# Cross-attention on one core: the work of the opening in another order

**Profile.** How to read it: one execution, slowest core, us unless ns; L and a number is a source line. 1 busy time by engine, 2 the same in 40 slices (tenths; PEclk the granted TensorE clock), 3 DMA queues, 4 the chain that set the end, 5 groups by cost and what they waited for, 6 DMA issues and landing times.

```text
span 380.6 us, 16925 instructions
## 1 busy us (share of the span) xinstructions
PE 355.5 (93%) x6736; PEld 249.0 (65%) x6736; DVE 234.6 (62%) x768; ACT 300.3 (79%) x397; POOL 6.1 (2%) x21
## 2 busy tenths in 40 slices
PE   7989999199999999999999999999999999799991
PEld 4666676057676767767676767676776767477660
DVE  5745966139395766759393948577584939378202
ACT  1545678258888888888889889889889889689990
POOL 4010000000000000000000000000000000000000
PEclk9988999689999999999999999999999999999997
DMA  6660918817557464638374564737373846336100
GB/s 208 239 207 27 342 73 310 260 45 249 155 184 212 160 201 144 215 102 294 86 272 127 212 184 158 232 129 209 130 258 85 300 101 235 93 127 195 11 3 8
DMA packets 40378, 64.55 MB, mean 170 GB/s; under 512 B 28064, under 2 KB 29344, under 8 KB 40352
## 3 DMA queue, kind: packets, MB, share of 16 engines
q1 hardware_dynamic: 39632, 63.28, 51.6%
q10 hardware_dynamic: 720, 0.89, 0.7%
HBM read 13.73 MB, written 0.82 MB: 38 GB/s over the span
## 4 chain that ended last, share of the span: by engine, by line
PE 82%; DVE 7%; DMA 4%; issue 3%; SPq 1%; ACT 1%; ACTq 0%; DVEq 0%
PE psum L583 31%; PE psum L568 25%; PE psum L506 12%; PE psum L515 11%; DMA query_rep<-late_low 2%; DMA bq_sb<-in_bq 2%; SPq L363 1%; DVE values L839 1%; DVE v_biased L829 1%; ACT probs L478 1%; PE psum L535 1%; DVE k_low L810 1%; DVE k_raw L786 1%; DVE query_bd L858 1%; PE psum L660 1%
## 5 line engine op out<-in xcount | busy, mean ns | idle before, releaser
L478 ACT ACTIVATE probs<-psum 121x800 f32<-121x800 f32 x384 | 293.0, 841 | 60.6 <-PE psum L568 60.6
L583 PE MATMUL psum<-probs,values 121*32 121x200 f32 x3072 | 155.7, 336 | 0.0
L583 PEld LDWEIGHTS psum<-probs,values 121*32 121x32 f32 x3072 | 96.8, 111 | 43.8 <-issue 19.8
L568 PEld LDWEIGHTS psum<-query_bd,k_parts 64*121 64x121 f32 x1536 | 92.5, 182 | 45.7 <-issue 39.3
L568 PE MATMUL psum<-query_bd,k_parts 64*121 64x200 f32 x1536 | 116.9, 282 | 1.2 <-ACT probs L478 0.8
L786 DVE TENSOR_SCALAR_CACHE_REDUCE k_raw<-psum,bk_sb 128x361 f32<-128x361 f32 (+2 forms) x63 | 37.6, 598 | 83.8 <-PE psum L506 83.8
L506 PE MATMUL psum<-keyT,wk_mixed 128*32 128x361 f32 (+2 forms) x504 | 53.3, 499 | 12.0 <-DVE k_raw L786 10.9
L515 PE MATMUL psum<-wv_sb,keyT 128*32 128x129 f32 (+1 forms) x1536 | 54.7, 277 | 0.0
L839 DVE TENSOR_SCALAR values<-v_biased,keep 121x128 f32<-121x128 f32 x192 | 43.1, 283 | 6.3
L515 PEld LDWEIGHTS psum<-wv_sb,keyT 128*32 128x32 f32 (+1 forms) x1536 | 38.0, 108 | 7.2 <-issue 0.6
L829 DVE TENSOR_TENSOR v_biased<-psum,bv_sb 121x384 f32<-121x384 f32 x64 | 35.1, 548 | 0.0
(11 more groups left out here) (70 smaller groups left out, 73.7 us busy)
## 6 DMA issues: line engine op xcount, KB each, us to landing
k_parts<-k_high SPq DMA_DIRECT2D x30, 722.0 KB, 4.6
k_parts<-k_low SPq DMA_DIRECT2D x30, 722.0 KB, 5.4
keyT<-in_ctxT SPq DMA_DIRECT2D x15, 722.0 KB, 4.3
query_rep<-late_high SPq DMA_DIRECT2D x2, 600.0 KB, 7.7
query_rep<-late_low SPq DMA_DIRECT2D x2, 600.0 KB, 7.9
residual<-in_x SPq DMA_DIRECT2D x64, 12.5 KB
out<-residual SPq DMA_DIRECT2D x64, 12.5 KB
k_parts<-k_high SPq DMA_DIRECT2D x2, 480.0 KB, 4.3
```

The lines of the kernel that those rows point to most:

```text
L478: nc.scalar.activation(probs[0:KTILE, u % PROB_SLOTS], scores_ps[0:KTILE, u % SCORE_SLOTS, :, 0:QCOLS], ACT.Exp, scale=SCALE).then_inc(pro ...
L568: mm = nc.tensor.matmul(scores_ps[0:KTILE, u % SCORE_SLOTS, j, n * TCOLS:(n + 1) * TCOLS], k_parts[rows, parity, t, kt * KTILE:(kt + 1) * ...
L583: mm = nc.tensor.matmul(o_spans[c * VCOLS:(c + 1) * VCOLS, half, :, :, 0:SPAN], values[0:KTILE, parity, kt, half * HALF_PAIRS + c, :], pro ...
```

**Old kernel.**

- median of 3 executions: 383.03 us (382.8 to 384.13)
- profiled execution, its time and its span: 382.34 us, 380.6 us
- TensorE matmul busy: 355.5 us (93%)
- ScalarE busy: 300.3 us (79%)
- VectorE busy: 234.6 us (62%)
- mean granted TensorE clock: 0.972
- exponentials (L478), 384 of them: 293.0 us, 841 ns each
- value products (L583): 155.7 us
- score products (L568): 116.9 us

**Computes.**

```python
# x (16, 100, 128) float32, ctx (16, 1444, 128) float32
H = 16; dh = 8
Q = jax.nn.relu(queries @ Wq + bq)
K = jax.nn.relu(keys @ Wk + bk)
V = jax.nn.relu(values @ Wv + bv)
# Qh, Kh, Vh: the same split into 16 heads of 8
scores = jnp.einsum('hbqd,hbkd->hbqk', Qh, Kh) * scale
key_mask = jnp.sign(jnp.abs(jnp.sum(keys, axis=-1)))
scores = jnp.where(key_mask[None, :, None, :] == 0.0, NEG, scores)
attn = jax.nn.softmax(scores, axis=-1)
q_mask = jnp.sign(jnp.abs(jnp.sum(queries, axis=-1)))
attn = attn * q_mask[None, :, :, None]
out = jnp.einsum('hbqk,hbkd->hbqd', attn, Vh)
return out.transpose(1, 2, 0, 3).reshape(B, Sq, D) + queries
```

**Change tried.** Batch 0's keys are projected ahead of its queries; the query bias is loaded ahead of the first queries. The second load of keys waits for the first one, and the residual of batch 0 is loaded after the key replication. The query groups 1 to 3 are projected between the first three score units instead of ahead of them, and ScalarE applies their activations between exponentials. The sums over x are made by four matmuls with 32 stationary columns of ones and 400 moving columns of x, instead of by 32 instructions with x stationary and one moving column; a transpose, a product on VectorE and one matmul lay the mask out. Value products of batch 0 wait for the values of their own key tile instead of for all. VectorE waits for the late queries' replication from the making of batch 4's query operands on, instead of from batch 2's on.

```diff
...
@@ -333,13 +341,14 @@
                              ).then_inc(first_keys_loaded[c], 16)
             sp.dma_start(wv_sb[:, 0:D], Wv).then_inc(wv_loaded, 16)
             sp.dma_start(bv_sb[:], bv.to_broadcast([P, D])).then_inc(wv_loaded, 16)
+            sp.wait_ge(first_keys_loaded[KCHUNKS - 1], 16)
             load_keys(1, 1)
-            sp.wait_ge(pads_zeroed, 4)
-            load_residual(0, 0)
             sp.wait_ge(k_high_ready, 1)
             replicate(0, k_high, (0, 2), BY_COPY)
             sp.wait_ge(k_low_ready, 1)
             replicate(0, k_low, (1, 3), BY_COPY)
+            sp.wait_ge(pads_zeroed, 4)
+            load_residual(0, 0)
             load_residual(1, 1)
             for ready, count, source, slots in ((q_relued, 2, q_high, (0, 1)), (q_split, 2, q_low, (2, 3))):
...
@@ -434,11 +452,11 @@
         def _(act):
             act.dma_start(bk_sb[:], bk.rearrange("(t i) o -> i t o", t=QUADS), allow_slow_non_contiguous=True
                           ).then_inc(bk_loaded, 16)
+            act.dma_start(bq_sb[:], bq.rearrange("(t i) o -> i t o", t=QUADS), allow_slow_non_contiguous=True
+                          ).then_inc(bq_loaded, 16)
             act.dma_start(xT_sb[:, 0:QB * SQ].rearrange("p (b q) -> p b q", b=QB), xT[:, 0:QB, :]
                           ).then_inc(first_xT_loaded, 16)
             act.dma_start(wq_sb[:], Wq).then_inc(wq_loaded, 16)
-            act.dma_start(bq_sb[:], bq.rearrange("(t i) o -> i t o", t=QUADS), allow_slow_non_contiguous=True
-                          ).then_inc(bq_loaded, 16)
             act.dma_start(xT_sb[:, QB * SQ:].rearrange("p (b q) -> p b q", q=SQ), xT[:, QB:, :]
                           ).then_inc(xT_loaded, 16)
@@ -461,8 +479,6 @@
                 nc.scalar.activation(query_bd[:, 0, :, h * SQ:(h + 1) * SQ],
                                      psum[:, Q_SPREAD_BANK, 0:QUADS * SQ].rearrange("p (t q) -> p t q", q=SQ),
                                      ACT.Copy, scale=blockmask[:, h:h + 1]).then_inc(first_q_spread, 1)
-            for g in range(1, QGROUPS):
-                relu_queries(g)
             for t in range(QUADS):
                 act.wait_ge(first_k_selected, t + 1)
@@ -478,6 +494,8 @@
                     nc.scalar.activation(probs[0:KTILE, u % PROB_SLOTS],
                                          scores_ps[0:KTILE, u % SCORE_SLOTS, :, 0:QCOLS],
                                          ACT.Exp, scale=SCALE).then_inc(probs_ready, 1)
+                    if isinstance(b, int) and b == 0 and u + 1 < QGROUPS:
+                        relu_queries(u + 1)
             batch(0, 0)
             pairs_loop(act, 1, B - 1, batch)
@@ -531,19 +549,20 @@
             def sum_queries(index):
                 work(index)
-                for b in range(B):
-                    mm = nc.tensor.matmul(work_ps[0:SQ, b:b + 1], xT_sb[:, b * SQ:(b + 1) * SQ], ones[:, 0:1],
-                                          start=True, stop=True)
+                pe.wait_ge(q_relued, QGROUPS)
+                for g in range(QGROUPS):
+                    mm = nc.tensor.matmul(work_ps[g * VCOLS:(g + 1) * VCOLS, 0:QB * SQ], ones[:, 0:VCOLS],
+                                          xT_sb[:, g * QB * SQ:(g + 1) * QB * SQ], start=True, stop=True)
                 mm.then_inc(work_filled, 1)
             def pick_rows(index):
                 work(index)
-                pe.wait_ge(rows_picked, 2)
-                for g in range(SPANS):
-                    mm = nc.tensor.matmul(work_ps[:, g * B:(g + 1) * B], row_pick[:, g, :], q_mask[:],
-                                          start=True, stop=True)
-                mm.then_inc(work_filled, 1)
+                pe.wait_ge(rows_picked, 1 + HALF_PAIRS)
+                pe.wait_ge(rows_grouped, 1)
+                nc.tensor.matmul(work_ps[:, 0:SPANS * B], row_pick[:].rearrange("p c r -> p (c r)"),
+                                 group_rows[:].rearrange("p g n -> p (g n)"), start=True, stop=True
+                                 ).then_inc(work_filled, 1)
             def scores(b, parity, u):
@@ -573,10 +592,15 @@
             def value_products(b, parity, u):
                 kt, half = divmod(u, HALVES)
-                if u == 0:
+                if isinstance(b, int) and b == 0:
+
+                    if u == 0:
+                        pe.wait_ge(q_relued, 1 + QGROUPS)
+                    if half == 0:
+                        pe.wait_ge(v_ready, 1 + kt + 1)
+                elif u == 0:
                     pe.wait_ge(v_ready, (KT + 1) * (b + 1))
-                    if not isinstance(b, int) or b > 0:
-                        pe.wait_ge(o_copied, b)
+                    pe.wait_ge(o_copied, b)
                 pe.wait_ge(probs_ready, UNITS * b + u + 1)
                 for c in range(HALF_PAIRS):
                     n, tile = divmod(c, TILES)
@@ -590,17 +614,17 @@
                 mm.then_inc(pv_done, 1)
             NEXT, AFTER = 1, 2
-            SUM, ROWS = -1, -2
+            ROWS = -1
             KEYS = tuple((c, AFTER) for c in range(KPARTS))
             VALUES = tuple((KPARTS + g, NEXT) for g in range(VGROUPS))
             SIDE_WORK = tuple((step,) for step in VALUES + KEYS)
-            FIRST_SIDE_WORK = (((SUM, NEXT), (0, NEXT)), ((1, NEXT), (2, NEXT)), ((3, NEXT), VALUES[0]), VALUES[1:2],
+            FIRST_SIDE_WORK = (((0, NEXT),), ((1, NEXT), (2, NEXT)), ((3, NEXT), VALUES[0]), VALUES[1:2],
                                VALUES[2:3], (VALUES[3], KEYS[0]), KEYS[1:3], (KEYS[3], (ROWS, NEXT)))
             LAST_SIDE_WORK = ((),) * CYCLES
             assert CYCLES == len(SIDE_WORK) == len(FIRST_SIDE_WORK) == len(LAST_SIDE_WORK)
             def batch(b, parity, first=False, last=False, keys=True):
-                used = works_before(b)
+                used = SUMS if first else works_before(b)
                 side = FIRST_SIDE_WORK if first else LAST_SIDE_WORK if last else SIDE_WORK
                 def next_scores(u):
...
@@ -675,52 +696,53 @@
             pe.wait_ge(ones_ready, 1)
             for _ in range(WARM_UPS):
                 nc.tensor.matmul(psum[:, Q_SPREAD_BANK, 0:P], ones[:], ones[:], start=True, stop=True)
-            pe.wait_ge(wq_permuted, 1)
-            pe.wait_ge(first_xT_loaded, 16)
-            project_queries(0)
             pe.wait_ge(wk_permuted, 1)
             for c in range(KCHUNKS):
+                if c == KCHUNKS - 1:
+                    pe.wait_ge(wq_permuted, 1)
+                    pe.wait_ge(first_xT_loaded, 16)
+                    project_queries(0)
                 pe.wait_ge(first_keys_loaded[c], 16)
                 project_keys(psum[:, K_BANKS[c], :], 0, c * BANK, min((c + 1) * BANK, SK)).then_inc(first_projected, 1)
+            def first_values(g):
+
+                if g < KCHUNKS:
+                    pe.wait_ge(first_evacuated, g + 1)
+                else:
+                    pe.wait_ge(q_relued, 2)
+                for n in range(VGROUP):
+                    mm = project_values(psum[:, V_BANKS[g], :], 0, g, n)
+                mm.then_inc(first_projected, 1)
+
+            def select_keys():
+
+                pe.wait_ge(first_k_low, 1)
+                pe.wait_ge(first_q_spread, TILE_HEADS)
+                for t in range(QUADS):
+                    select(psum[:, K_SPREAD_BANKS[t], :], t, k_high[:, 0:BANK], k_low[:, 0:BANK],
+                           K_HIGH, K_LOW).then_inc(first_k_selected, 1)
+
+            pe.wait_ge(wv_loaded, 32)
+            pe.wait_ge(pads_zeroed, 2)
+            first_values(0)
+            first_values(1)
             pe.wait_ge(selectors_made, 1)
             pe.wait_ge(q_split, 1)
             for t in range(QUADS):
                 mm = select(psum[:, Q_SPREAD_BANK, t * SQ:(t + 1) * SQ], t, q_high[:, 0:SQ], q_low[:, 0:SQ],
                             Q_HIGH, Q_LOW)
             mm.then_inc(first_q_selected, 1)
-            pe.wait_ge(xT_loaded, 16)
-            for g in range(1, QGROUPS):
-                project_queries(g)
-
-            def first_values(g):
-
-                if g > 0:
-                    pe.wait_ge(first_evacuated, g)
-                for n in range(VGROUP):
-                    mm = project_values(psum[:, V_BANKS[g], :], 0, g, n)
-                mm.then_inc(first_projected, 1)
-
-            def select_keys():
-
-                pe.wait_ge(first_k_low, 1)
-                for t in range(QUADS):
-                    if t > 0:
-                        pe.wait_ge(q_relued, 2 + t)
-                    else:
-                        pe.wait_ge(first_q_spread, TILE_HEADS)
-                    select(psum[:, K_SPREAD_BANKS[t], :], t, k_high[:, 0:BANK], k_low[:, 0:BANK],
-                           K_HIGH, K_LOW).then_inc(first_k_selected, 1)
-
-            pe.wait_ge(wv_loaded, 32)
-            pe.wait_ge(pads_zeroed, 2)
-            first_values(0)
-            first_values(1)
-            select_keys()
             first_values(2)
             first_values(3)
```

(96 more changed lines are left out.)

**Forecast.** The prediction took ScalarE and TensorE to run in lockstep in the steady stretch, with two ScalarE holes in the first 80 us shifting all later batches. 383.0 - 10.1 - 3.5 - 1.5 = 367.9 us; predicted 368.0, range 364.0 to 371.5.

**After the run.** Run time went down by 5.3%.

The changed kernel takes 363.42 us (median of 4, 363.39 to 363.68), the kernel before beside it 383.58 us (median of 4, 382.8 to 385.9). The ratio is 0.9466, with a 95% interval of 0.9424 to 0.9509. The profiled spans are 361.2 and 380.6 us, 19.4 us apart; the medians are 20.2 us apart, as the profiled run of before (382.34 us) was 1.2 us faster than its median. What follows goes by the spans.

The account below looks back on a forecast made before the run.

Parts of the forecast that it names:

- VectorE's wait for the late queries: At 69.3 us ScalarE waits 10.44 us behind VectorE's 9.4 us wait; moving that to batch 4's operands returns 10.1 us.
- Sums over x and the hole behind the first six exponentials: At 24.0 us ScalarE waits 7.22 us; four wide products, about 0.9 us, replace sums of 3.28 us: 3.5 us back.
- The three query activations among the exponentials: Opening, on ScalarE: activations of 0.6 us each among the exponentials, counted against the gain from the wide sums.
- The reason given for the clock: After the narrow sums the clock is 0.50 in 25 to 30 us; with wide ones it probably stays up in part.
- Batch 0's keys ahead of its queries, bias loaded earlier: Opening: removes VectorE's 1.05 us wait for the queries and work ahead of the key chain; 1.5 us.
- Other waits of ScalarE in batch 0: Excess waits of batch 0, which hang on VectorE and transfers; no gain counted.
- nothing changes in the steady stretch: Steady stretch: three exponentials take 2.30 us and wait about 0.3 us for the next scores; this stays as it was.

**Why the prediction fell short.**

The forecast was 368.0 us, with 364.0 us as its lower end; the kernel takes 363.42 us. The main cause of the outcome stands as forecast: VectorE no longer waits in batch 1 for queries that batch 2 does not need, and this alone is worth 10.2 us (with batches 1 and 2 written out ahead of VectorE's loop, 381.91 us became 371.75 us when only this wait was moved). The forecast of the remainder was too small, and one part of it was overlooked: a standstill of VectorE late in the run, worth 2.6 us.

- VectorE's wait for the late queries (those of batches 4 to 15), 10.1 us forecast. Right: ScalarE's wait of 10.44 us became 0.28 us, the exponentials behind it came 10.15 us further forward, and none of it was lost to transfers.
- Sums over x and the hole behind the first six exponentials, 3.5 us forecast. Mis-sized: 4.2 us. The wide sums alone (eight instructions with 400 moving columns for the 32 with one) took the kernel before from 383.4 to 378.5 us, of which its trace shows 3.7 us in this place; the narrow ones put into the changed kernel cost 4.25 us. The three query activations among the exponentials, which were counted against the gain, fell into time in which ScalarE would have waited. The reason given for the clock held in part: without the narrow sums it stayed up longer, but they are not what makes it fall. In the kernel before it fell in 24 to 26 us and was at 0.50 until 30 us. With wide sums alone in that kernel it fell all the same (0.51 in 22 to 24 us), behind a stretch in which TensorE worked 1.46 of 2 us, and was back at 1.00 from 26 us on. In the changed kernel, query projections stand between the first scores, TensorE works 2.00 of 2 us in 20 to 22 us, and the clock stays at 1.00, that is 2.4 GHz; with the narrow sums put back into it, it fell again to 0.50. So the narrow sums had to go for that, and their going was not enough. That the query projections are the other part is read from the traces; no run has them alone. The Trainium skill, "TensorE: Matmul & The Clock Gate", What's actually happening, says that the gate follows how busy TensorE has been recently. The run with wide sums alone agrees; but in the changed kernel with the narrow sums the clock fell behind two windows with 2.00 of 2 us, and in the changed kernel it stayed up behind one with 1.16 of 2 us (16 to 18 us), so the busy time of the profile does not tell by itself when it falls.
- Batch 0's keys ahead of its queries, bias loaded earlier, 1.5 us forecast. Mis-sized: the first exponential starts 2.04 us earlier. This part was read from the two traces and not run by itself.
- Other waits of ScalarE in batch 0 were counted as zero. Batch 1 gave 0.4 us: one wait of 0.72 us became the usual 0.32. Its reason was not followed up.
- That nothing changes in the steady stretch is the step that failed. The kernel before has a hole at 324.7 us: VectorE stands 3.42 us in the middle of four like instructions, in the first batch behind its loop, with a packet of the queue that carries its program passing, and ScalarE then waits 2.81 us. The changed kernel has no such wait, and its lead grows there by 2.6 us. This is a side effect of the longer code ahead of the loop and no merit of the new order. With only batches 1 and 2 written out on VectorE in the kernel before, the hole moved 16 instructions on and shrank to 1.29 us, and four idle memsets more removed it; with 15 idle memsets added to the changed kernel, it came back with 4.09 us and cost 5.0 us in all (368.41 us). The row was in the trace of the kernel before; the forecast summed up the first 80 us alone.

By the two spans: 2.0 + 4.2 + 0.4 + 10.15 + 2.6 = 19.4 us. The forecast had 15.1 us, and without this late hole the time would have come out near 366 us, inside its range.

What stays open: why the hole is 3.4 us in one place, 1.3 us in another, 4.1 us in a third and none in a fourth. In all three holes VectorE goes on 1.4 to 1.6 us after a packet of the transfer queue q14 has passed (ends at 326.54, 336.70 and 309.57 us, next instruction at 328.08, 338.06 and 311.13 us). q14 is the queue whose packets rose from five to six when VectorE's program alone grew. In the first and the third hole VectorE had stood for 1.6 and 2.2 us when the packet began; in the second it passed while VectorE still had 0.93 us of work in hand; in the changed kernel (310.14 to 310.45 us) while VectorE waited 1.85 us for TensorE. A fetch hidden behind such work or such waits would explain the sizes. This was argued from the rows and not shown. That the standstill is the loading of program is itself read from three things: nothing is awaited, the packet of q14 ahead of each restart, and the dependence on place. A packet of the other program queue, q8, says nothing, as one passes every 3.5 to 11.5 us in this part of every kernel here.

**What to carry to other kernels.**

Search the whole run for the bottleneck engine's waits above its usual one before summing up a change, and not only the stretch that the diff names; a hole behind a loop, marked "issue" in the midst of like instructions, can come or go with any edit that changes the length of an engine's program, and so can hide or feign a gain of 1 to 5 us. To test for it, add a few idle instructions far ahead and see whether the hole moves. And let a wait stand where its data are first needed: one wait for the late queries, two batches too early, cost more here than everything else in the opening.

**What the runs showed of the hardware that was not expected.**

- A stretch of program without branches can still have a standstill that fits the loading of program: VectorE stood 1.29, 3.42 and 4.09 us in three layouts of nearly the same program, each time in the first batch behind its loop. The other packets of the queue that carries VectorE's program (in the kernel before at 28.95, 48.50 and 376.44 us) passed without a wait of VectorE for "issue". The Trainium skill, "Runtime: NRT & Kernel Launch", Instruction fetch mechanics, calls the crossing of a block of program mostly hidden; that agrees with those packets and not with the three holes, where the measurement decides.
- A standstill of 4.09 us of VectorE cost 5.0 us in all, more than itself, because TensorE idled 3.15 us and then ran at 0.50 for some 6 us.
- The kernel before scatters by 3.8 us (382.12 to 385.95, 13 runs), the changed one by 0.3 us (363.39 to 363.68, 4 runs). Four kernels with the same opening had a hole of 5.88, 7.22, 7.48 and 9.08 us behind the sixth exponential, by the time at which the clock fell: where it fell late in the 32 narrow sums they took 3.28 us, and 5.49 us where it fell ahead of them. In the changed kernel the clock does not fall there.
- Thirty-two instructions with one moving column and 100 stationary ones took 2.90 us at full clock (put into the changed kernel), eight with 400 moving columns and 32 stationary ones 0.88 us, although these move 100 times as many columns in all. The count of instructions, each with its stationary columns to load, costs more here than the moving columns.
